# A mixture of 160 experts: gates of three rounds in four brought as fp32 rows by DMA instead of a selecting product, weights rounded by ScalarE

**Trace summary.** How to read it: one execution, slowest core, us unless ns; L and a number is a source line. 1 busy time by engine, 2 the same in 40 slices (tenths; PEclk the granted TensorE clock), 3 DMA queues, 4 the chain that set the end, 5 groups by cost and what they waited for, 6 DMA issues and landing times.

```text
span 454.6 us, 5544 instructions
## 1 busy us (share of the span) xinstructions
PE 410.9 (90%) x1830; PEld 289.5 (64%) x1830; DVE 371.4 (82%) x498; ACT 263.3 (58%) x393; POOL 178.6 (39%) x142
## 2 busy tenths in 40 slices
PE   0688999997679997997998799999999999999995
PEld 0576767765444345665775577777777777777774
DVE  3987887787778736847999999999999999987786
ACT  1452545634475453776656477666667666666762
POOL 3354345530059800482253344444555555500000
PEclk9859999999695587799999999999999999999999
DMA  6310111111002110001011111111111011000001
GB/s 187 119 32 10 39 63 35 36 48 53 0 0 93 50 45 1 0 1 49 1 49 51 50 49 50 49 50 49 50 51 43 28 33 48 5 3 1 3 2 46
DMA packets 11972, 17.89 MB, mean 39 GB/s; under 512 B 4112, under 2 KB 8104, under 8 KB 11944
## 3 DMA queue, kind: packets, MB, share of 16 engines
q1 hardware_dynamic: 10656, 16.00, 11.9%
q10 hardware_dynamic: 1288, 1.53, 1.1%
HBM read 17.00 MB, written 0.52 MB: 39 GB/s over the span
## 4 chain that ended last, share of the span: by engine, by line
PE 75%; DVE 15%; issue 4%; ACT 4%; ACTq 1%; DMA 1%; DVEq 0%
PE psum L1153 22%; PE psum L1155 19%; PE psum L1154 19%; PE psum L1461 3%; PE psum L1343 2%; PE psum L1374 2%; DVE nmax L979 2%; DVE stats L782 1%; DVE xn L794 1%; DVE nmax_pad L988 1%; PE psum L1250 1%; PE psum L1165 1%; PE psum L1315 1%; ACT stacks L749 1%; PE psum L1352 1%
## 5 line engine op out<-in xcount | busy, mean ns | idle before, releaser
L1153 PE MATMUL psum<-xT_hi,w_hi 128*128 128x512 f32 x224 | 96.8, 432 | 3.2 <-ACT k L620 1.3
L1154 PE MATMUL psum<-xT_lo,w_hi 128*128 128x512 f32 x224 | 89.3, 399 | 0.0
L1155 PE MATMUL psum<-xT_hi,w_lo 128*128 128x512 f32 x224 | 89.2, 398 | 0.0
L460 POOL TENSOR_TENSOR w_hi<-raw,const 128x512 fp32r<-128x512 f32 (+1 forms) x36 | 38.6, 1073 | 111.1 <-PE psum L1155 99.0
L1153 PEld LDWEIGHTS psum<-xT_hi,w_hi 128*128 128x128 f32 x224 | 42.5, 190 | 27.8 <-issue 11.2
L1113 DVE TENSOR_TENSOR stacks<-hw,stacks 128x1024 fp32r<-128x1024 f32 x40 | 58.8, 1470 | 0.9
L749 ACT ACTIVATE stacks<-hw 128x1024 fp32r<-128x1024 f32 x40 | 42.3, 1058 | 24.9 <-DVE hw L1107 24.9
L463 POOL TENSOR_TENSOR w_lo<-raw,w_hi 128x512 fp32r<-128x512 f32 (+1 forms) x36 | 53.5, 1486 | 2.8
L1155 PEld LDWEIGHTS psum<-xT_hi,w_lo 128*128 128x128 f32 x224 | 42.7, 190 | 10.2
L1154 PEld LDWEIGHTS psum<-xT_lo,w_hi 128*128 128x128 f32 x224 | 42.7, 191 | 6.9 <-issue 0.2
L1153 PE MATMUL psum<-stacks,h_all 128*128 128x512 f32 x96 | 38.4, 400 | 0.0
(11 more groups left out here) (245 smaller groups left out, 856.1 us busy)
## 6 DMA issues: line engine op xcount, KB each, us to landing
raw<-w_in SPq DMA_DIRECT2D x20, 512.0 KB, 3.5
raw<-w_in SPq DMA_DIRECT2D x8, 384.0 KB, 3.1
sel<-sel_in SPq DMA_DIRECT2D x20, 32.0 KB, 3.3
resid<-x SPq DMA_DIRECT2D x1, 512.0 KB, 4.0
par<-split_in ACTq DMA_DIRECT2D x1, 464.0 KB, 9.1
par<-split_in ACTq DMA_DIRECT2D x1, 337.0 KB, 5.8
conv_w_sb<-conv_w SPq DMA_DIRECT2D x1, 256.0 KB, 5.1
out<-resid SPq DMA_DIRECT2D x1, 256.0 KB, 2.3
```

The source lines that it names most:

```text
L460: pool.tensor_tensor(high, full, const[:, ONES:ONES + 1].broadcast_to([P, width]), ALU.mult)\
L1153: mm(dst, wh, rh, start=start, stop=False)
L1154: mm(dst, wh, rl, start=False, stop=False)
L1155: return mm(dst, wl, rh, start=False, stop=stop)
```

**Timings so far.**

- time, median of 3 runs: 455.21 us (453.41 to 455.61)
- profiled execution: its own time, its span: 456.4 us, 454.6 us
- TensorE busy: 410.9 us (90%)
- VectorE busy: 371.4 us (82%)
- ScalarE busy: 263.3 us (58%)
- GpSimd busy: 178.6 us (39%)
- bytes moved by DMA: 17.89 MB

**Computes.**

```python
logits = x @ router_w.T + expert_bias[None, :]
probs = jax.nn.sigmoid(logits)
top_w, top_idx = jax.lax.top_k(probs, TOP_K)                 # TOP_K = 8
top_w = top_w / (jnp.sum(top_w, axis=-1, keepdims=True) + 1e-09)
top_w = top_w * ROUTED_SCALE
combine = jnp.zeros((T, NUM_EXPERTS), dtype=x.dtype)         # 1024 x 160
combine = combine.at[jnp.arange(T)[:, None], top_idx].set(top_w)
h1 = jax.nn.silu(jnp.einsum('th,eih->eti', x, w_gate))
h1w = h1 * combine.T[:, :, None]
routed = jnp.einsum('eti,ehi->th', h1w, w_down)
shared = jax.nn.silu(x @ w_gate_shared.T) @ w_down_shared.T
return (routed + shared).reshape(B, S, H)
```

**Change tried.**

- The experts of a round are laid out so that every fourth round (0, 4, 8, 12, 16) takes its gates from the first 40 experts' columns. Only these 40 are split into three bf16 parts, turned and spread by the matmul (`combT1` is one block of 1,024 columns and not four). The 0/1 matrices for them are loaded at once at the start of the stage.
- The gates of the other 120 experts are masked in fp32 (`odd_gates`), turned by TensorE in fp32, copied to `gate_rows` and stored to DRAM. In the other 15 rounds two DMAs for each half round read them back, each row repeated to 64 partitions, into one of three SBUF buffers of 128x2048 fp32. `weigh1` then reads the gates from SBUF. Its DMAs are issued by the queue that also brings the weights.
- From round 5 on ScalarE makes the high parts of the weights (`high_ups`, `high_downs`), and GpSimd only subtracts (`low_weights1`).
- The sums of the gates (`sum_gates`) and their reciprocals stand at unit 64 of 80 and not at unit 4. The turning, the copies and the first gate matmul stand between the first up products and not behind them.

```diff
+SELS = EC // 2
+BLOCK = E1 // KT
+KE = E1 - BLOCK
...
+SUMS_AT = 64
+NSPREAD = 3
+ODD_AT, COMB_AT, GATES_AT, SHARED_AT = 5, 9, 11, 13
+SCALAR_FROM = 5
...
-        mask1 = gate1[:, 3, :, :].rearrange("p n e -> p (n e)").bitcast(BF16)[:, 0:NT * E1]\
-            .rearrange("p (n e) -> p n e", e=E1)
-        parts1 = sb("parts1", [P, NT, KT * ROW_GROUPS, CELL], BF16)
-        combT1 = sb("combT1", [P, KT, NT * P], BF16)
+        last1 = gate1[:, 3, :, :].rearrange("p n e -> p (n e)")
+        mask1 = last1.bitcast(BF16)[:, 0:NT * BLOCK].rearrange("p (n c) -> p n c", c=BLOCK)
+        odd_gates = last1[:, NT * BLOCK:NT * E1].rearrange("p (n e) -> p n e", e=KE)
+        more_room = sb("more_room", [P, 4 * HALF])
+        parts1 = more_room[:, 0:NT * P // 2].bitcast(BF16).rearrange("p (n c r) -> p n c r", n=NT, r=CELL)
+        combT1 = sb("combT1", [P, NT * P], BF16)
+        gate_rows = sb("gate_rows", [KE, NT * P])
...
-        prob_parts1 = turned[:, :].bitcast(BF16)[:, 0:3 * NT * E1]\
-            .rearrange("p (n c j e) -> p n c j e", n=NT, j=3, e=EC)
+        prob_parts1 = turned[:, :].bitcast(BF16)[:, 0:3 * NT * BLOCK]\
+            .rearrange("p (n g j e) -> p n g j e", n=NT, j=3, e=EC)
+        spread = (turned[:, :], more_room[:, :], gate1[:, 2:4, :, :].rearrange("p a n e -> p (a n e)")[:, 0:4 * HALF])
...
+        sel1 = sb("sels1", [P, SELS, P], BF16)
...
-            return a[:, t0:t1, :].rearrange("p n (c e) -> p n c e", e=EC)
+            return a[:, t0:t1, 0:BLOCK].rearrange("p n (g e) -> p n g e", e=EC)
+
+        def period_gates(w):
+
+            r, half, _ = pairs_of(w)
+            return r // KT * 2 + half + 1
+
+        def spread_index(r, half):
+
+            return (r - r // KT - 1) * 2 + half
+
+        def spread_units(n):
+
+            r, half = n // 2 + n // (2 * (KT - 1)) + 1, n % 2
+            return PER1 * r + 2 * half + 2
...
-            def load_sel(r):
-                if r < 2:
-                    sp.wait_ge(l0_gates, UNITS0)
-                else:
-                    sp.wait_ge(l1_gates, 2 * (r - 1))
-                sp.dma_start(sel[r % 2][:, :], sel1_in[r, :, :].bitcast(BF16)).then_inc(l1_sel_loaded[r % 2], 16)
-
-            for r in range(2):
+            def spread_gates(r, half):
+                n = spread_index(r, half)
+                slot = n % NSPREAD
+                if n >= NSPREAD:
+                    sp.wait_ge(l1_hw, spread_units(n - NSPREAD))
+                elif n == 0:
+                    sp.wait_ge(parts1_ready, len(GATE_SETS))
+                elif n == 1:
+                    sp.wait_ge(combT1_psum, 1)
+                rows_of = gate_dram.rearrange("(k g q i) t -> k q i g t", k=KT - 1, g=ROW_GROUPS, i=2)
+                for i in range(2):
+                    src = rows_of[r % KT - 1, r // KT, i, :, half * HALF:(half + 1) * HALF]
+                    sp.dma_start(spread[slot][i * INTER:(i + 1) * INTER, :].rearrange("p (g t) -> p g t", g=ROW_GROUPS),
+                                 src.unsqueeze(0).broadcast_to([INTER, ROW_GROUPS, HALF])).then_inc(l1_spread[slot], 16)
+
+            sp.dma_start(sel1[:, :, :].rearrange("p q c -> p (q c)"), sel1_in.bitcast(BF16)).then_inc(l1_sel_loaded, 16)
+            for r in range(NUP + 2):
                 load_weights(r)
-                load_sel(r)
-            for r in range(2, NUP + 2):
-                load_weights(r)
+            sp.wait_ge(gate_rows_ready, 2)
+            sp.dma_start(gate_dram, gate_rows[:, :]).then_inc(gate_rows_stored, 16)
+            sp.wait_ge(gate_rows_stored, 16)
+            for half in range(2):
+                spread_gates(1, half)
             for r in range(2, ROUNDS1):
-                if r + NUP < ROUNDS1:
-                    load_weights(r + NUP)
-                load_sel(r)
+                for half in range(2):
+                    if r % KT > 0:
+                        spread_gates(r, half)
+                    if half == 0 and r + NUP < ROUNDS1:
+                        load_weights(r + NUP)
...
+            def low_weights1(r):
+
+                pool.wait_ge(l1_up_hi, r - SCALAR_FROM + 1)
+                pool.tensor_tensor(up_lo[r % NUP], raw[r % 2][:, 0:HALF], up_hi[r % NUP].bitcast(F32), ALU.subtract)\
+                    .then_inc(l1_up_split, 2)
+                pool.wait_ge(l1_down_hi, r - SCALAR_FROM + 1)
+                pool.tensor_tensor(down_lo[r % NDOWN], raw[r % 2][:, HALF:2 * HALF], down_hi[r % NDOWN].bitcast(F32),
+                                   ALU.subtract).then_inc(l1_down_split, 2)
...
-                split1(r)
+                (low_weights1 if r >= SCALAR_FROM else split1)(r)
...
-                for k in (2, 3):
-                    act.wait_ge(combT1_psum, k + 1)
-                    act.activation(combT1[:, k, :], bank[2 + k].bitcast(BF16), ACT.Copy).then_inc(combT1_act, 1)
+                act.wait_ge(combT1_psum, 1)
+                act.activation(combT1[:, HALF:2 * HALF], bank[3].bitcast(BF16)[:, 0:HALF], ACT.Copy).then_inc(combT1_act, 1)
...
+            def high_ups(h):
+
+                r, i = divmod(h + 1, 2 * PER1)
+                r += NUP - 1
+                if i == 0 and SCALAR_FROM <= r < ROUNDS1:
+                    act.wait_ge(l1_loaded[r % 2], 16 * (r // 2 + 1))
+                    act.wait_ge(l1_up, h + 1)
+                    act.activation(up_hi[r % NUP], raw[r % 2][:, 0:HALF], ACT.Copy).then_inc(l1_up_hi, 1)
+
+            def high_downs(w):
+
+                r, i = divmod(w - 3, PER1)
+                r += NDOWN - 1
+                if w >= 3 and i == 0 and SCALAR_FROM <= r < ROUNDS1:
+                    act.wait_ge(l1_loaded[r % 2], 16 * (r // 2 + 1))
+                    act.wait_ge(l1_down, PER1 * (r - NDOWN + 1))
+                    act.activation(down_hi[r % NDOWN], raw[r % 2][:, HALF:2 * HALF], ACT.Copy).then_inc(l1_down_hi, 1)
...
-                if h in (2, 4, 6):
-                    prob_middle(h // 2 - 1)
-                if h == 7:
+                if h < len(GATE_SETS):
+                    prob_middle(h)
+                if h == COMB_AT - 1:
+                    copy_combT()
+                if h == COMB_AT:
                     shared_silus()
...
-            copy_combT()
...
+                for i in range(ups_before(k), ups_before(k + 1)):
+                    high_ups(i)
+                for i in range(2):
+                    high_downs(2 * k + i)
...
+            dve.wait_ge(prob_ready, len(GATE_SETS))
+            dve.scalar_tensor_tensor(odd_gates, key1[:, :, BLOCK:E1], -1e38, prob1[:, :, BLOCK:E1], ALU.is_lt, ALU.mult)\
+                .then_inc(odd_ready, 1)
...
-            for k in (0, 1):
-                dve.wait_ge(combT1_psum, k + 1)
-                dve.tensor_copy(combT1[:, k, :], bank[2 + k].bitcast(BF16)).then_inc(combT1_dve, 1)
+            for half in range(2):
+                dve.wait_ge(odd_psum, half + 1)
+                dve.tensor_copy(gate_rows[:, half * HALF:(half + 1) * HALF], bank[4 + half][0:KE, :])\
+                    .then_inc(gate_rows_ready, 1)
+            dve.wait_ge(combT1_psum, 1)
+            dve.tensor_copy(combT1[:, 0:HALF], bank[2].bitcast(BF16)[:, 0:HALF]).then_inc(combT1_dve, 1)
...
-                dve.wait_ge(l1_gates, w // 2 + 1)
+                r, half, pair = pairs_of(w)
+                if r % KT == 0:
+                    dve.wait_ge(l1_gates, period_gates(w))
+                    gates = psum[:, 2 + pair:4 + pair, :]
+                else:
+                    n = spread_index(r, half)
+                    dve.wait_ge(l1_spread[n % NSPREAD], 32 * (n // NSPREAD + 1))
+                    gates = by_part(spread[n % NSPREAD][:, pair * HALF:(pair + 2) * HALF])
                 if w >= NHW:
                     dve.wait_ge(l1_hi, w + 1 - NHW)
                     dve.wait_ge(l1_lo, w + 1 - NHW)
-                at = 2 + 2 * (w % 2)
-                dve.tensor_tensor(weighed[w % NHW].rearrange("p (i q) -> p i q", i=2),
-                                  silus[w % NSILU].rearrange("p (i q) -> p i q", i=2), psum[:, at:at + 2, :],
-                                  ALU.mult).then_inc(l1_hw, 1)
+                dve.tensor_tensor(by_part(weighed[w % NHW]), by_part(silus[w % NSILU]), gates, ALU.mult).then_inc(l1_hw, 1)
...
-                if 4 <= w < 4 + NT:
-                    sum_gates(w - 4)
-                    sum_gates(w - 3)
-                if w == 4 + NT:
+                if SUMS_AT <= w < SUMS_AT + NT:
+                    sum_gates(w - SUMS_AT)
+                    sum_gates(w - SUMS_AT + 1)
+                if w == SUMS_AT + NT:
...
-                    for k in range(KT):
-                        for t in range(t0, t1):
-                            last = nc.tensor.transpose(bank[2 + k].bitcast(BF16)[:, t * P:(t + 1) * P],
-                                                       parts1[:, t, k * ROW_GROUPS:(k + 1) * ROW_GROUPS, :]
-                                                       .rearrange("p c r -> p (c r)"), ident_bf[:, :])
```

(73 more changed lines are left out.)

**Effect.** Faster: a run takes 3.8% less time than it did.

The changed kernel takes 437.78 us (median, 437.61 to 437.95), 17.6 us less than the 455.41 us of the kernel before (median of four runs, the three above and one beside the changed kernel). The ratio is 0.9616, 95% interval 0.9578 to 0.9653. The profiled execution took 437.61 us, with a span of 435.8 us against 454.6.

What follows compares the result with a forecast made beforehand. The prediction took TensorE and VectorE, almost level, to bound the last layer's rounds. Gate groups 11 us, late sums 2 and the start 3 summed to 16 us saved, giving 439 us, range 431 to 450.

Steps and rivals of the forecast that it cites:

- gate groups that leave TensorE: Last layer's rounds: thirty of forty groups go, at most 15.7 us; two thirds of the saving kept, 11 us.
- late gate sums: They free VectorE where TensorE idled 2.4 us of a window: 3 us gained, 1 us back later, 2 us net.
- the start of the stage: TensorE idled 2.7 us of 15 around turning and copying four blocks of gates; now one block: 3 us.
- VectorE would tie with TensorE: Half rounds after the change: VectorE needs 5.7 us against TensorE's 5.6, so two thirds of the saving are kept.
- The third that was lost: Part of the at most 15.7 us from gate groups not kept, as VectorE and TensorE tie in a half round.
- a weighing with two SBUF operands could now meet GpSimd's subtraction: VectorE's half round: weighing reads two SBUF operands and can meet GpSimd's one subtraction; 4.9 + 0.8 = 5.7 us.
- The step that took 3.9 us for the 1 MB of a half round: Gate spreads at about 270 GB/s: 3.9 us in a half round of 5.6, issued two half rounds ahead, so hidden.
- The strongest rival: 2 KB pieces land more slowly, every weighing waits, half rounds take 6.4 us, kernel 462 us; chance of slower 0.07.

**Why the prediction was right, and where single terms were not.**

The forecast was 439 us, the time is 437.8. The gain was split in three: 11 us from gate groups that leave TensorE, 2 us net from late gate sums, 3 us at the start of the stage.

**The main cause of the gain.** Thirty of forty gate groups (four small matmuls each) leave TensorE, which sets the pace of the later rounds. With these thirty groups run again for nobody, the changed kernel takes 448.8 us in place of 437.8: they are worth 11.1 us of the 17.6. By the traces they make up 11.8 of the 12.0 us won between the first weighing and that of the last half round; the other 6.8 us of the 18.8 between the profiled executions were won before the first weighing. That holds only because ScalarE rounds the weights in place of GpSimd. With this one part undone the kernel takes 457.7 us, 20 us more, and all of the gain is gone.

**The gate groups: size right, place not as said.** The prediction kept 11 of 15.7 us (two thirds are 10.5) because VectorE would tie with TensorE in every half round at 5.7 against 5.6 us. This step failed, and that the size fits is in part luck. From round 8 on half rounds do last 5.65 to 5.73 us, but four rounds together last 45.6 us, which is TensorE's work for them (192 matmuls at 0.233 us and two gate groups), and with GpSimd's subtractions cut down, so that VectorE meets none, they last 45.7. The third that was lost lies elsewhere: from the second half of round 6 on a group costs 0.54 us and all of it is won; before that VectorE is the bound from round 2 on (busy 34.18 of 35 us, TensorE 32.28), and ten groups more on TensorE cost only 1.1 us together.

**Collisions of VectorE with GpSimd: foreseen for the subtraction, not priced for the rounding.** The prediction said that a weighing with two SBUF operands could now meet GpSimd's subtraction, and counted 0.8 us of VectorE's time. It does meet it: 15 of the 60 weighings with both operands in SBUF took 2.3 us in place of 1.22. None with an operand in PSUM was stretched, although GpSimd ran beside 29 of the 80 (for over 0.3 us) of the kernel before. The Trainium skill states the rule ("SBUF — State Buffer", section "SBUF: two separate sides"): a VectorE operation with two SBUF inputs and a GpSimd operation that reads SBUF exclude each other for the whole instruction. The trace agrees: a subtraction of GpSimd, which takes 1.30 us alone, started at 265.86 us, while a weighing ran until 266.62, and ended at 267.78; the weighing queued next ended at 268.87, 1.09 us behind it. What the prediction left out was a price for the rounding: it counted that GpSimd loses it, and nothing for what would happen if it stayed. As long as weighing reads PSUM, moving it to ScalarE brings about 5 us (452.5 us for the kernel before with that part alone), and none of that in the steady rounds, which stay at 6.1 us. Once weighing reads SBUF, four GpSimd operations a round stretch four VectorE operations in a row, and a round needs 13.06 us, more than the 12.2 of before. So the two parts belong together, and their worth doesn't add up from runs of each alone.

**The gate sums: right within what can be seen.** Forecast 2 us net. Put back early in the changed kernel they cost 2.8 us by the trace. The median rises by 0.6 only (438.3 us), but the stage before ran at a higher clock there and brought the first weighing 3.0 us forward. Moved alone in the kernel before they bring 4.7 us by the trace (451.9 us). The sums and the rounding relieve the same VectorE in rounds 0 to 5, and only once: from the second half of round 0 to round 6 the kernel before takes 65.1 us, with late sums alone 60.4, with the rounding moved alone 60.6, and with the whole change 60.5.

**The start: the net is right, the path has two halves.** The first weighing came 6.8 us earlier, since one block of gates is turned and copied in place of four and that work stands among the first products: VectorE starts to copy the turned gates of the matmul at 199.48 us in place of 205.34. The first half round then took 9.3 us in place of 6.2: VectorE waits 1.5 us for the shared expert's product and 1.7 us for ScalarE's rounded values, which stand close together now. Net 3.7 us, forecast 3. No run undid this part alone.

**The transfers: the size was wrong and did no visible harm.** The step that took 3.9 us for the 1 MB of a half round, from the rate of the weights, failed. Four windows of the changed kernel, the first with gate rows only, the second with hardly anything else, the third with weights, the last with both:

```profile
core 0: us, PE busy (x) PEld busy (x) DVE busy (x) ACT busy (x) POOL busy (x), PEclk, DMA share, GB/s
207.00:212.00 5.00, 4.45 (x20) 2.70 (x20) 3.69 (x4) 4.67 (x9) 0.84 (x1) 1.00 1.04 206
281.00:283.00 2.00, 2.00 (x10) 1.44 (x9) 2.00 (x3) 1.96 (x5) 0.00 (x0) 1.00 1.01 195
297.50:298.50 1.00, 1.00 (x6) 0.83 (x5) 0.80 (x2) 0.78 (x2) 0.00 (x0) 1.00 0.86 344
285.00:385.00 100.00, 100.00 (x441) 78.66 (x439) 93.03 (x71) 81.29 (x124) 29.55 (x17) 1.00 0.86 191
```

At a full share gate rows move 195 to 206 GB/s, so 1 MB takes about 5.1 to 5.4 us (an estimate from these rates), and their issues land 7.3 to 9.1 us later in the median. The strongest rival, in which the pieces land too slowly and every weighing waits (462 us), had the first half right and not the second. VectorE waited for none of them, as they are issued two half rounds ahead, and every fourth round has none. In the steady rounds from 285 to 385 us the DMA share is 0.86: there is little left.

**What bounds the kernel now.** TensorE from round 8 on, with its 24 matmuls a half round and the gate groups of every fourth round, and in front of that, from round 2 on, mostly VectorE with GpSimd's subtraction. With the subtraction cut to 8 of 512 columns (the low parts of the weights are then mostly old values) the kernel takes 433.5 us: 4.3 us, or 4.1 by the traces, is what the remaining collisions cost, and all of it arises before round 8.

**What to carry to other kernels.**

- Moving an operand of a VectorE operation from PSUM to SBUF changes who can stop it. Before such a move, count what GpSimd runs beside it; here 1.22 us became 2.3 us per meeting, and the move paid only after GpSimd's work was halved.
- Work taken from the engine that sets the pace is worth its full time only in the stretches where that engine does set it. Count the rounds bound by another engine separately: here ten of thirty groups were nearly worthless (1.1 us together), twenty gave 0.54 us each. Measure it over a whole period: the common half round became 0.1 us shorter without the collisions, and four rounds no shorter.
- Parts of a change that relieve the same engine in the same stretch don't add; undo each in the changed kernel, and try it alone in the old one.

**What the runs showed of the hardware.**

- A group of four matmuls with 30 rows each, in four row groups, costs TensorE 0.52 to 0.54 us in a stream of 0.233 us matmuls. It issues at once, but the gap ahead of it and the first matmul behind it are longer. The Trainium skill ("TensorEngine Tiling (Array Packing)", section "Key Properties") says that a change of the tiling mode drains TensorE. The trace fits this: 0.33 us from the last full matmul's start to the group and about as much from it to the next, at 0.233 between full ones.
- Two DMAs that each fill 64 partitions move 195 to 206 GB/s with the engines' share at 1.0; weights that fill 128 partitions reached 344 GB/s at 0.86 over one microsecond. The Trainium skill ("SBUF — State Buffer", section "Door 1: The DMA port swizzle (why `[64,N]` ≈ `[32,N]`)") says that partitions 0 to 63 reach only 8 of the 16 ports and gives 196 GB/s for them at 1 MiB. Its section "Can I just issue two DMAs to hit both halves?" says that a second DMA on the other half brings only 6% more. The measured rates are near these. The pieces are 2 KB here and 4 KB for the weights, and the rows are read 64 times over; no run told these apart from the ports.
- A transfer of weights queued behind three sets of gate rows was issued at 206.16 us and landed about 15 us later. ScalarE's rounding stood behind it, and GpSimd idled 13.3 us behind that, and TensorE was full from 215 to 230 us all the same. What it costs wasn't tried.
